# Counts loaded back in transfers of 28 and 64 rows, with the odd rows by themselves

## What was changed

In `load_counts` the row of zeros is no longer part of the first transfer of half 1: each half takes the same number of rows (28 of 32 tiles first), and the row of zeros is loaded by itself just ahead. In `find_slots` with counts in memory, the last two rows of each half are loaded ahead by themselves, with a semaphore of their own, and the eight transfers of parts have 64 rows instead of 66. The bytes are the same.

```diff
@@ load_counts, first routing
                 for h in range(2):
-                    first = 0 if at + low == 0 and h == 1 else at + low + h
-                    sp.dma_start(back[first:at + high + h, h], counts1[first + 1 - h:at + high + 1, h])\
+                    rows = slice(at + low + h, at + high + h)
+                    sp.dma_start(back[rows, h], counts1[rows.start + 1 - h:rows.stop + 1 - h, h])\
                       .then_inc(back_in, 16)
@@
             for b in range(2):
                 sp.wait_ge(counts_out[b], 16 * (NG - 1))
                 sp.wait_ge(rest_out, 32)
+                if b == 0:
+                    sp.dma_start(back[0:1, 1], counts1[0:1, 1]).then_inc(back_in, 16)
                 load_counts(b, 0, GT * (NG - 1))
@@
-            sp.wait_ge(back_in, 16 * 8)
+            sp.wait_ge(back_in, 16 * 9)
@@ find_slots
+        pairs_in = sem("pairs_in")
@@
-            for n, landed in enumerate(counts_in if counts is not None else ()):
-                of = slice(n * PART, (n + 1) * PART)
+            if counts is not None:
+                whole = T // P
                 for h in range(2):
-                    rows = counts[1 - h:1 - h + TILES, h, of]
-                    sp.dma_start(cnt[0:TILES, h, of, :], rows).then_inc(landed, 16)
+                    sp.dma_start(cnt[whole:TILES, h], counts[1 - h + whole:1 - h + TILES, h])\
+                      .then_inc(pairs_in, 16)
+                for n, landed in enumerate(counts_in):
+                    of = slice(n * PART, (n + 1) * PART)
+                    for h in range(2):
+                        rows = counts[1 - h:1 - h + whole, h, of]
+                        sp.dma_start(cnt[0:whole, h, of, :], rows).then_inc(landed, 16)
@@
         def _(dve):
+            if counts is not None:
+                dve.wait_ge(pairs_in, 32)
             for n, landed in enumerate(counts_in):
```

## What the kernel has to compute

```python
logits = x @ gate_w.T                            # 64 experts
topk_p, topk_i = jax.lax.top_k(softmax(logits), 8)
onehot = one_hot(topk_i.reshape(-1), 64)
pos = take(cumsum(onehot, axis=0) - 1, topk_i)   # place in the expert
dispatch = zeros((64, 128, H)).at[topk_i, pos].set(x_rep, mode='drop')
y = down(silu(gate(dispatch)) * up(dispatch))    # per expert
out = (y[topk_i, pos] * weight * (pos < 128)).sum(over the 8)

x = x + 0.5 * ffn(layernorm(x))
x = x + mixer(layernorm(x))                      # projections, conv, gating
x = x + 0.5 * ffn(layernorm(x))
```

## Baseline

| what | value |
|---|---|
| the profiled execution's own time | 2893.76 us |
| its span | 2892.2 us |
| TensorE (PE) busy | 2646.9 us, 92% |
| VectorE (DVE) busy | 1455.9 us, 50% |
| ScalarE (ACT) busy | 1162.9 us, 40% |
| GpSimd (POOL) busy | 839.7 us, 29% |
| DMA, mean over the span | 165 GB/s |
| counts loaded back, first layer (L338) | 3 of 448 KB, 1 of 464 KB, 2 of 96 KB, 2 of 64 KB |
| counts loaded back, second layer (L687) | 8 of 264 KB, issued from 2269.03 us in 3.47 us |
| TensorE's granted clock, 177 to 218 us and 2262 to 2310 us | 0.50 |

### One profiled run, no edit

The page is one execution under the profiler, slowest core; times in us unless marked ns, Lnnn a source line. Parts: engine busy times, 40 slices in busy tenths (PEclk is TensorE's granted clock), DMA queues, the critical chain, the costliest instruction groups (busy, mean ns, idle before and its releaser), DMA issues. The chain is left out here.

```text
span 2892.2 us, 35921 instructions
## 1 busy us (share of the span) xinstructions
PE 2646.9 (92%) x11266; PEld 1867.4 (65%) x11266; DVE 1455.9 (50%) x3275; ACT 1162.9 (40%) x1987; POOL 839.7 (29%) x1204
## 2 busy tenths in 40 slices
PE   8958999999968999999999999999998499999997
PEld 7945555555546777777777777777776355555554
DVE  6834222222236677876777867768876312222221
ACT  5631111111135666665665756656654011111111
POOL 2103444454412121111221121221121144454453
PEclk9857999999989999999999999999999599999999
DMA  7847999999920111110111100111100589999996
GB/s 236 264 125 275 331 330 332 321 337 336 309 59 15 44 48 46 48 47 2 47 47 46 47 33 16 47 48 46 48 34 4 205 272 335 335 336 333 326 337 172
DMA packets 145653, 478.47 MB, mean 165 GB/s; under 512 B 32648, under 2 KB 32904, under 8 KB 145176
## 3 DMA queue, kind: packets, MB, share of 16 engines
q1 hardware_dynamic: 102556, 368.16, 35.7%
q0 software_dynamic: 43008, 109.34, 14.6%
HBM read 401.65 MB, written 92.57 MB: 171 GB/s over the span
## 5 line engine op out<-in xcount | busy, mean ns | idle before, releaser
L1534 PE MATMUL c_chunk<-c_xt_hi,w_in_hi 128*128 128x512 f32 x1024 | 415.9, 406 | 6.4 <-ACT c_temp L1431 4.6
L1535 PE MATMUL c_chunk<-c_xt_lo,w_in_hi 128*128 128x512 f32 x1024 | 408.3, 399 | 0.0
L1536 PE MATMUL c_chunk<-c_xt_hi,w_in_lo 128*128 128x512 f32 x1024 | 407.9, 398 | 0.0
L1522 POOL TENSOR_TENSOR c_gated<-c_gated,c_silu_z 128x512 f32<-128x512 f32 x128 | 166.6, 1302 | 550.7 <-ACT c_silu_z L1446 550.3
L1222 DVE SCALAR_TENSOR_TENSOR c_temp<-c_xs,c_taps,c_temp 128x512 f32<-128x512 f32 x384 | 287.3, 748 | 41.3 <-ACT c_temp L1431 30.4
L1534 PEld LDWEIGHTS c_chunk<-c_xt_hi,w_in_hi 128*128 128x128 f32 x1024 | 195.1, 191 | 54.1 <-ACT c_temp L1431 7.0
L1536 PEld LDWEIGHTS c_chunk<-c_xt_hi,w_in_lo 128*128 128x128 f32 x1024 | 194.6, 190 | 48.0
L1535 PEld LDWEIGHTS c_chunk<-c_xt_lo,w_in_hi 128*128 128x128 f32 x1024 | 195.2, 191 | 44.3
L62 POOL TENSOR_TENSOR c_rstd<-c_mv,minus_half 128x4 f32<-128x4 f32 x32 | 40.2, 1257 | 616.4 <-DVE c_neg_mean L1281 592.4
L1576 PE MATMUL c_out<-c_w_out_hi,c_half_hi 128*128 128x512 f32 x512 | 206.9, 404 | 13.0 <-ACT c_half_hi L1367 13.0
L1577 PE MATMUL c_out<-c_w_out_lo,c_half_hi 128*128 128x512 f32 x512 | 201.9, 394 | 0.0
(11 more groups left out here) (209 smaller groups left out, 5165.1 us busy)
## 6 DMA issues: line engine op xcount, KB each, us to landing
ma_w<-moe_w SPq DMA_DIRECT2D x192, 768.0 KB, 7.3
mb_w<-moe_w SPq DMA_DIRECT2D x192, 768.0 KB, 7.2
r_x<-x SPq DMA_DIRECT2D x16, 1024.0 KB, 5.4
x<-x SPq DMA_DIRECT2D x16, 1024.0 KB, 6.5
c_x<-x SPq DMA_DIRECT2D x16, 1024.0 KB, 5.5
x<-c_x POOLq DMA_DIRECT2D x16, 1024.0 KB, 4.8
out<-c_x POOLq DMA_DIRECT2D x16, 1024.0 KB, 6.9
w_stage<-w_in SPq DMA_DIRECT2D x16, 256.0 KB, 5.5
```

Of the source, the lines that this page charges most:

```text
L1522: pool.tensor_tensor(gated[:, m, :], gated[:, m, :], silu_z[m % 2][:, :], ALU.mult)\
L1534: pe.matmul(bank, a[0], b[0], start=start, stop=False)
L1535: pe.matmul(bank, a[0], b[1], start=False, stop=False)
L1536: return pe.matmul(bank, a[1], b[0], start=False, stop=stop)
```

## Measured

Run time stayed within half a per cent, down by 0.38%.

The changed kernel takes 2882.75 us (median of six runs, 2878.88 to 2887.85) against 2893.57 us of the kernel before in the same runs (2888.91 to 2897.64): a ratio of 0.9962, 95% interval 0.9947 to 0.9978, so 0.4% faster. The profiled execution took 2879.17 us, with a span of 2877.6 us.

A forecast was written before the change was run, and what follows sets the result against it. The prediction took the whole program to be held at two waits for counts from device memory; -15 - 3 + 0.5 = -17.5 us gave 2879 us, range 2870 to 2887.

The forecast's parts named there:

- this step: Wait for counts after the first routing: without the 29-row transfer, the last loads go out some 15 us sooner, -15 us.
- 29 divides into no smaller equal shares: First routing: the 29-row transfer (464 KB) runs on one engine at 27 GB/s, 17 us; 28-row ones spread out.
- The second term: Count loads before the second experts: 64 rows instead of 66 take 8 us instead of 11 for 2.1 MB, -3 us.
- more engines, so more bytes per second: Count loads before the second experts: rate rises from 190 GB/s at share 0.74 to 257 GB/s, -3 us.
- The two added issues: Two added transfers before the second experts: 3.47/8 us each, +0.9 us at most, partly hidden; +0.5 in the sum.
- The sum: Whole program, both places where it waits for counts: -15 - 3 + 0.5 = -17.5 us, kept through to the end.

## Looking back

### Why the prediction was right, and where a term was off

**The main cause is one transfer of 29 rows that one DMA engine carried alone, and the store that queued behind it.** After the first routing SyncE could not issue the last loads of the counts until the last stores had landed. In the kernel before, the issue of the last store took 14.19 us, the wait for the stores another 5.9, and the loads went out at 206.71 us, while the DMA engines were 0.06 busy, a sixteenth, at 27 GB/s. With 28 rows and the row of zeros by itself the issue takes 0.37 us and the wait 4.7, the loads go out at 191.71, and find-slots starts at 203.39 instead of 217.99 us: -14.6 us. The prediction had -15 us for this step, by this mechanism. With the change in `load_counts` alone, find-slots also started at 203.1 us and the time was 0.9924 of before (0.9890 to 0.9958). Why a loaded engine holds up the issue itself, no run shows.

**It is the number of rows, as the prediction said** (29 divides into no smaller equal shares). With the row of zeros put back into the first transfer, but 28 rows in it, the loads went out at 191.05 us, as early as in the changed kernel. With the row of zeros apart and another transfer of 28 rows cut into 23 and 5, the wait was back: 206.41 us, with the DMA at 0.06 and 26 GB/s. Neither 23 nor 29 can be cut into equal shares; 28 can. The Trainium skill, page "DMA: Bandwidth & Descriptors", section "Why a DMA increments its semaphore by 16 and not by 1", gives the rule: a transfer runs on the largest number of engines, up to 16, that divides the slowest dimension of both sides. The traces agree: one engine's share for 29 and for 23 rows, all of them (1.03) for 64, and 0.74 for 66, where the rule gives 11 of 16.

**The second term was mis-sized: -2.5 us predicted, about -0.4 us measured.** For the second layer, where transfers of 64 rows take the place of 66, the prediction scaled the rate with the number of engines, from 190 GB/s at 0.74 busy to 257 GB/s at full: -3 us, and +0.5 us for two added issues. The engines did fill, to 1.03 to 1.05, but the rate was 203 to 205 GB/s, at which 2.1 MB take some 0.7 us less than at 190 (an estimate from the two rates). From the first load to the last sum it took 14.0, 14.2, 14.2, 14.6 and 15.6 us in five traces with 64 rows (mean 14.5), and 14.6, 15.0 and 15.2 in three with 66 (mean 14.9); the difference of 0.4 us is smaller than the spread of either. The step that failed is "more engines, so more bytes per second". What limits these loads is where they go: eight loads of 64 rows of 4 KB moved at 199 to 213 GB/s, after 250 in the first window, into partitions 0 to 63 and, otherwise alike, at 279 to 334 GB/s into partitions 32 to 95. The page "SBUF — State Buffer" of the Trainium skill, section "Door 1: The DMA port swizzle (why `[64,N]` ≈ `[32,N]`)", says that partitions 0 to 63 reach only half of this memory's sixteen ports, and measured 196 GB/s for them; the 203 GB/s here agree with it. So the 0.74 of the engines had nearly all that these partitions take, and the rest could not help. Nor was the rest idle for long in the kernel before: from 2276 to 2282 us the weights came in beside the counts, and together they moved 256 to 261 GB/s at 1.04 to 1.05.

**The two added issues were priced about right.** They stand ahead of the eight loads, which therefore leave 0.65 us later (2250.85 after 2250.20 us); the prediction had 0.5 us. Counted from the first of the eight, the last sum came 1.1 us sooner by the means (13.8 us with 64 rows, 14.9 with 66), so the added issues took more than half of a small gain. An issue of a 64-row transfer also takes 0.596 us where one of 66 rows took 0.352, but the eight leave within 5.0 us, and the data take about 10.

**The gain reaches the end, within the scatter of the runs.** On the path the change takes off 14.6 us at the first place and about 0.4 at the second, 15.0 in all; predicted were 17.5. The ratios of the whole change are 0.9962 (0.9947 to 0.9978) and, in a second set of runs, 0.9963 (0.9946 to 0.9979), which is 11 us and 6 to 16 us by the intervals. The 15.0 us lie within both, near the end. The profiled executions differ by 14.6 us, but the first experts were 5.4 us shorter and the second ones 5.2 us longer with the change, which cancels by chance. These stages, which the change does not touch, vary by themselves: in eight traces of this kernel and its variants the first experts (a) lasted 570.7 to 581.5 us and the second (b) 585.1 to 591.2, with no order by whether the long wait after the first routing was there (means of 576.4 and 575.2 us in a, 587.1 and 587.8 in b, with the wait and without it). The unchanged kernel alone ran between 2878.16 and 2905.95 us in one set. So no stage was found that gives time back, but some 4 us on average can't be excluded with this scatter. The parts do not add up either: with the change in `load_counts` alone the time was 0.9924 of before, with the one in `find_slots` alone 0.9977, which together would be 0.9901, more than the whole change gained. The mix of executions is a small part of it at most: of the 18 runs of the kernel before in that set, the six with a mean granted clock above 0.965 took 2902.7 us on average and the ten below 0.95 took 2890.8, while only one of the 7 and one of the 12 runs of the parts were above 0.965. Among the runs below 0.95 the parts are 18.6 and 3.4 us faster, and the whole change, in the second set, 8.8 us; the rest stays open.

**The predicted time, 2879 us with a range of 2870 to 2887, holds the measured 2882.75; that it fell so near is in part luck.** The sum was taken off 2897.04 us, and the kernel before had a median of 2893.57 us in the runs beside the changed one, 3.5 us less; the gain by the medians was 10.8 us where 17.5 were predicted, 6.7 us less. The two errors partly cancel.

### What to carry to other kernels

Look at the number of rows of every transfer: here 29 rows, and 23, went on a single engine at 26 to 28 GB/s and held up the store issued behind them, while 28 rows did not. A DMA share of 0.06 with idle compute engines was the mark of it, and cutting off the odd row cured it. But more engines help only until another limit is met: compare the rate of the transfer with what other transfers reach at the same DMA share (203 against 414 GB/s here) before counting on them.

### What was not expected of the hardware

The issue of a small store behind a loaded engine is itself held: 64 KB took 13.68 to 15.23 us to issue in three traces with 29 or 23 rows ahead of it, and 0.37 in the five without. Loads into 64 partitions differ by which 64 they are: 199 to 213 GB/s for 0 to 63 (250 at first), 279 to 334 GB/s for 32 to 95. A transfer of 64 rows costs SyncE 0.596 us to issue, one of 66 rows 0.352, with less data in it.
